# Products of zeros ahead of the first projection, and the first weights in a DMA of their own

## The chip, the cores and the metric

The kernel runs on all 8 NeuronCores of one Trainium2 chip, in two dies of four cores. Each core works on its own inputs and there is no exchange between them. The metric is the device time of the slowest core, in microseconds. A core has a matrix engine (TensorE, PE in the rows; its weight loads are PEld), VectorE (DVE), ScalarE (ACT), GpSimd (POOL) and SyncE (SP). DMAs are issued from the queues of SyncE and ScalarE.

## The reference

One transformer block, post-norm, in f32: attention with 16 heads of depth 8 on x of shape (4, 1024, 128), then a mixture of 8 experts of which the best 2 per token count.

```python
qkv = jnp.einsum('bse,ef->bsf', x, w_qkv)
q, k, v = ...                                  # 16 heads of 8
scores = jnp.einsum('bhsd,bhtd->bhst', q, k) * scale
attn = jax.nn.softmax(scores, axis=-1)
out = jnp.einsum('bhst,bhtd->bhsd', attn, v)
...
x = _layernorm(x + attention(x) @ w_out)
probs = softmax(x @ router_w.T); weights, indices = top_k(probs, 2)
h = silu(gate) * up                            # per expert, 256 wide
x = _layernorm(x + sum of the two experts' outputs, weighted)
```

## The kernel before

Each core takes 512 tokens of one sequence as queries and all 1024 tokens of that sequence as keys. It holds x transposed (xT_sb, 128 features by 1024 tokens) in two halves of 512 columns (BANK). Queries are worked on in 2 groups of 256 tokens (G) and 8 pairs of heads. For every pair, TensorE first multiplies queries by keys once so that VectorE can take each row's maximum (score_max, line 480; find_max, line 875), the maxima go back into the operands as a shift, and then a second product gives the shifted scores that ScalarE exponentiates. The experts follow.

Work is ordered by hand: each engine has its own program, written out in one block per engine, with semaphores between them. TensorE, VectorE and ScalarE run through the same loop over n, which starts at -8; the first maxima belong to n = -8.

The start is a chain of its own. Only the heads of the first depth are needed at first. The columns of w_qkv are laid out on the host so that these 32 columns (SLOTS * D) stand first in the q part and first in the k part. ScalarE issues one DMA for the q and k weights together (w_qk_sb, line 727, semaphore qk_in) and one for a small table of signs (line 728), loads its function table with a first activation (line 730), waits for the weights and copies the 32 columns of each of q and k three times over into w_rows_sb (line 735, rows_spread). SyncE issues the first half of x (line 324), waits for qk_in and for that half, and only then issues the second half (line 327), the v weights and two experts. TensorE multiplies (project, line 445) three times: q into psO, the first half of k into psM, the second half of k into the bank called wide; the third waits for the second half of x. ScalarE lifts each result (line 744), VectorE adds (line 865, lay_first), and the first products for the maxima (line 480) can start. VectorE's first reduction (line 875) comes right after. The remaining columns of q and k are used later, in project_late (line 543), first after the scores of n = -7.

VectorE clears zero_sb, 128x256 in bf16, at its very start (line 858, semaphore zero_ready). TensorE uses it in idle_products (line 455): products of zeros by zeros into psO, 6 at each of the steps n = 0 and n = 1.

Of the kernel before, what the change touches and what calls it, by code (L numbers as in the profile page):

```python
# [27 lines left out]
P = 128  # L28
B, S, E = 4, 1024, 128
H, D = 16, 8  # L30
# [3 lines left out]
G = OWN // GROUPS  # L34
# [21 lines left out]
SLOTS = P // SLOT  # L56
# [4 lines left out]
AHEAD = 8  # L61
TURN_AFTER = 0
IDLE_STEP = 6
IDLE_FROM = 0
LATE_AT = [1, 2, 3, 5, 6]
TURN_OUT = 5
# [94 lines left out]
def post_ln_block(nc, head_rows, xT, xres, w_qkv, w_out, router_t, w13, w2, out):  # L161
    share_scratch = nc.dram_tensor("share_scratch", (GROUPS, NX * GT, P), F32).ap()

    with ExitStack() as ctx:
        def sb(name, shape, dt=F32):
            return ctx.enter_context(nc.sbuf_tensor(name, shape, dt))

        def bank(name, columns=BANK):
            return ctx.enter_context(nc.psum_tensor(name, [P, columns], F32))

        def sem(name):
            return ctx.enter_context(nc.semaphore(name))
# [6 lines left out]
        w_qk_sb = sb("w_qk_sb", [P, 2, E])  # L179
# [12 lines left out]
        zero_sb = sb("zero_sb", [P, IDLE_COLS], BF16)  # L192
# [48 lines left out]
        psO = bank("psO")  # L241
# [3 lines left out]
        y_turned_in = [[psM[:, t * P:(t + 1) * P] for t in range(GT)], [psB[(STEPS - 3 + t) % BUFFERS][:, 0:P] for t in range(GT)]]  # L245

        qk_in, v_in, signs_in = sem("qk_in"), sem("v_in"), sem("signs_in")
        weights_cleared, rows_spread = sem("weights_cleared"), sem("rows_spread")
        x_in = [sem(f"x_in{i}") for i in range(2)]
        weights_in, xres_in = sem("weights_in"), sem("xres_in")  # L250
# [4 lines left out]
        zero_ready = sem("zero_ready")  # L255
# [29 lines left out]
        def late_bank(j):  # L285
            return (psO, psM, psO, psO, psM)[j]
# [151 lines left out]

        @block.tensor
        def _(pe):  # L440
            def project(i):

                _, target, which, half = FIRST[i]
                pe.wait_ge(x_in[half], 16)
                nc.tensor.matmul(target, w_rows_sb[:, which, :], xT_sb[:, half * BANK:(half + 1) * BANK],  # L445
                                 start=True, stop=True).then_inc(projected, 1)

            for i in range(len(FIRST)):
                pe.wait_ge(rows_spread, FIRST[i][2] + 1)
                project(i)  # L450

            def idle_products(count, target, adds=False):

                for _ in range(count):
                    nc.tensor.matmul(target, zero_sb[:, 0:P], zero_sb[:, 0:target.shape[1]], start=not adds, stop=not adds)

            def buffer_free(kind, n):

# [64 lines left out]
            def take_misc(reader, count):  # L523
                if misc_reader:
                    pe.wait_ge(*misc_reader.pop())
                misc_reader.append((reader, count))

            def project_late(j):

                kind, half = LATE[j]  # L530
                if late_bank(j) is psM:
                    take_misc(late_read, j + 1)
                else:
                    pe.wait_ge(*((late_read, 1 if j == 2 else j) if j > 0 else (first_laid, 1)))
                if kind == "v":
                    pe.wait_ge(v_in, 16)
                    pe.wait_ge(x_in[half], 16)
                    tiles = KEY_TILES // 2
                    for u in range(tiles):
                        token = (half * tiles + u) * P  # L540
                        last = nc.tensor.matmul(late_bank(j)[:, u * P:(u + 1) * P], xT_sb[:, token:token + P], w_v_sb[:, :], start=True, stop=True)
                else:
                    last = nc.tensor.matmul(late_bank(j)[:, :], w_qk_sb[:, 0 if kind == "q" else 1, :],
                                            xT_sb[:, half * BANK:(half + 1) * BANK], start=True, stop=True)
                last.then_inc(late_projected, 1)
# [113 lines left out]
            for n in range(-AHEAD, ENTRIES - AHEAD):  # L659
                if n >= 0:  # L660
                    score(n)
                score_max(n + AHEAD)
                if n + AHEAD in LATE_AT:
                    project_late(LATE_AT.index(n + AHEAD))
                if n == IDLE_FROM:
                    pe.wait_ge(zero_ready, 1)
                    pe.wait_ge(late_read, len(LATE))
                if IDLE_FROM <= n < LAG:
                    idle_products(IDLE_STEP, psO[:, 0:G])
                if n >= LAG:  # L670
                    times_v(n - LAG)
                for pg in pair_turned_at(n):
                    if pg == 0:
                        pe.wait_ge(ident_ready, 1)
                    turn_max(pg)
                if PER_QUAD < n < ENTRIES - PER_QUAD and n % PER_QUAD == TURN_OUT:
                    turn_out(n // PER_QUAD - 1)
                if n == AT_TURN:
                    turn_att(0)
                if n == AT_PROJECT:  # L680
                    project_out(0)
# [42 lines left out]

        @block.scalar
        def _(act):
            act.dma_start(w_qk_sb[:, :, :].rearrange("p k c -> p (k c)"), w_qkv[:, 0:2 * E]).then_inc(qk_in, 16)
            act.dma_start(signs_sb[:, :], head_rows).then_inc(signs_in, 16)
            act.wait_ge(zero_ready, 1)
            nc.scalar.activation(unread[:, :], zero_sb[:, 0:1], ACT.Identity)  # L730
            act.wait_ge(weights_cleared, 1)
# [125 lines left out]
        def _(dve):  # L857
# [3 lines left out]
            def lay_first(i):  # L861

                rows, source, _, _ = FIRST[i]
                dve.wait_ge(lifted, i + 1)
                nc.vector.tensor_tensor(rows, source, lift[:, i, :].bitcast(F32), ALU.add).then_inc(first_laid, 1)  # L865
# [274 lines left out]
```

## Time and profile before

| what | us |
|---|---|
| median of 3 runs | 155.9 (155.84 to 155.91) |
| the profiled execution | 155.63 |
| its span on the slowest core (core 0) | 153.8 |
| its span on the fastest core (core 1) | 152.9 |
| TensorE busy, of the span | 141.0 (92%) |
| VectorE busy | 119.9 (78%) |
| ScalarE busy | 99.3 (65%) |
| GpSimd busy | 25.7 (17%) |

The span runs from the first to the last instruction of a core; the time of an execution holds 1.8 us more around it. Busy shares are averages over the whole span. In the page's slices TensorE's first slice (3.8 us) is empty, the second is eight tenths busy.

### The profile page before, as it was taken

The numbers are of one execution on the slowest core, as the hardware profiler recorded it, in microseconds if no ns is written. First come the engines' busy times: TensorE is split into PE (matmuls) and PEld (weight loads), VectorE is DVE, ScalarE is ACT, GpSimd is POOL, SyncE is SP. The second block draws the span as 40 slices with busy tenths as digits, with TensorE's granted clock in tenths as the row PEclk, the third lists the DMA queues.
The fourth block names the chain that finished last, engine by engine and source line by source line (L and its number), as shares of the span: only waits on it lengthen the run. The fifth ranks groups of instructions, "written<-read, shape, count | busy, mean of one in ns | idle before, by whom it ended". The sixth has DMA issues, their size and how long they took to land.

```text
span 153.8 us, 4277 instructions; the slowest of 8 cores (152.9 to 153.8 us)
## 1 busy us (share of the span) xinstructions
PE 141.0 (92%) x1776; PEld 98.2 (64%) x1776; DVE 119.9 (78%) x215; ACT 99.3 (65%) x149; POOL 25.7 (17%) x36
## 2 busy tenths in 40 slices
PE   0798979999999999999999999999999999999960
PEld 0332556555665665655656665677899999999950
DVE  4059989898998989989999999845189895466763
ACT  3345458998998898897888787879732672323100
POOL 7913600320330330230000001010001100001000
PEclk9999999999999999999999999999999999999999
DMA  3571356373173300000000000000090004500011
GB/s 101 110 182 34 77 145 138 86 195 105 31 162 107 103 7 0 5 1 4 1 5 1 4 1 7 0 5 0 6 253 19 6 0 52 223 4 0 0 34 34
DMA packets 6290, 8.64 MB, mean 56 GB/s; under 512 B 992, under 2 KB 3776, under 8 KB 6272
## 3 DMA queue, kind: packets, MB, share of 16 engines
q1 hardware_dynamic: 5888, 7.99, 20.2%
q10 hardware_dynamic: 384, 0.40, 1.1%
q8 instruction: 14, 0.23, 0.6%
q14 instruction: 4, 0.03, 0.1%
HBM read 6.30 MB, written 0.28 MB: 43 GB/s over the span
## 4 chain that ended last, share of the span: by engine, by line
PE 70%; issue 11%; ACT 7%; DVE 4%; DMA 4%; POOL 1%; POOLq 0%; DVEq 0%; ACTq 0%
PE psO L515 19%; PE wide L499 11%; PE wide L480 10%; ACT probs L767 5%; PE psO L655 5%; PE wide L614 5%; PE wide L616 4%; PE wide L615 4%; DMA w_qk_sb<-w_qkv 2%; PE psM L556 2%; DMA KX<-k_parts 2%; DVE maxima L875 2%; PE psM L550 1%; PE psO L445 1%; PE wide L445 1%
## 5 line engine op out<-in xcount | busy, mean ns | idle before, releaser
L875 DVE TENSOR_REDUCE maxima<-wide 128x2 f32<-128x1024 f32 x64 | 77.5, 1222 | 5.7 <-PE wide L480 4.6
L767 ACT ACTIVATE probs<-wide 128x1024 f32<-128x1024 f32 x64 | 65.1, 1023 | 10.5 <-PE wide L499 8.7
L515 PE MATMUL psO<-probs,VX 128*32 128x128 f32 x1024 | 40.4, 278 | 0.0
L480 PE MATMUL wide<-KX,QX 32*128 32x512 f32 x128 | 31.8, 495 | 2.2 <-DMA KX<-k_parts 0.9
L515 PEld LDWEIGHTS psO<-probs,VX 128*32 128x32 f32 x1024 | 24.3, 109 | 13.0 <-issue 11.4
L499 PE MATMUL wide<-QX,KX 32*128 32x256 f32 x256 | 31.0, 325 | 0.0
L499 PEld LDWEIGHTS wide<-QX,KX 32*128 32x128 f32 x256 | 18.7, 183 | 10.3 <-issue 8.6
L835 ACT ACTIVATE silu_sb<-wide 128x512 f32<-128x512 f32 x16 | 9.6, 599 | 17.2 <-PE wide L616 17.1
L614 PE MATMUL wide<-x1T_hi,w_hi 128*128 128x256 f32 x64 | 20.6, 322 | 0.0
L480 PEld LDWEIGHTS wide<-KX,QX 32*128 32x128 f32 x128 | 11.9, 183 | 10.0 <-DVE KX L865 3.0
L616 PE MATMUL wide<-x1T_hi,w_lo 128*128 128x256 f32 x64 | 18.1, 283 | 0.0
L615 PE MATMUL wide<-x1T_lo,w_hi 128*128 128x256 f32 x64 | 18.1, 282 | 0.0
L416 POOL TENSOR_TENSOR w_lo<-w_in,w_hi 128x512 fp32r<-128x512 f32 x8 | 10.2, 1273 | 39.7 <-ACT w_hi L761 39.7
L1038 DVE TENSOR_TENSOR silu_sb<-wide,silu_sb 128x512 f32<-128x512 f32 x16 | 10.9, 689 | 7.5 <-PE wide L616 7.5
L655 PE MATMUL psO<-hT,w_sb 128*128 128x256 f32 x60 | 14.9, 378 | 0.0
L422 POOL TENSOR_TENSOR var<-moment,minus_half 128x2 f32<-128x2 f32 x4 | 2.8, 696 | 65.2 <-DVE moment L923 65.2
L614 PEld LDWEIGHTS wide<-x1T_hi,w_hi 128*128 128x128 f32 x64 | 12.2, 191 | 0.9 <-issue 0.6
L615 PEld LDWEIGHTS wide<-x1T_lo,w_hi 128*128 128x128 f32 x64 | 12.2, 191 | 0.2
L616 PEld LDWEIGHTS wide<-x1T_hi,w_lo 128*128 128x128 f32 x64 | 12.2, 190 | 0.0
L655 PEld LDWEIGHTS psO<-hT,w_sb 128*128 128x128 f32 x60 | 10.5, 190 | 1.0
L1047 DVE TENSOR_TENSOR hT<-silu_sb,share_in 128x512 f32<-128x512 f32 x16 | 11.1, 704 | 0.0
L445 PE MATMUL psO<-xT_sb,w_rows_sb 128*128 128x512 f32 x2 | 2.1, 1140 | 4.8 <-ACT w_rows_sb L735 4.8
(118 smaller groups left out, 108.9 us busy)
## 6 DMA issues: line engine op xcount, KB each, us to landing
w_in<-w SPq DMA_DIRECT2D x8, 256.0 KB, 3.4
share_in<-share_scratch SPq DMA_DIRECT2D x2, 768.0 KB, 5.8
w_sb<-w SPq DMA_DIRECT2D x8, 128.0 KB, 3.6
KX<-k_parts SPq DMA_DIRECT2D x3, 256.0 KB, 4.4
xT_sb<-xT SPq DMA_DIRECT2D x2, 256.0 KB, 3.5
share_in<-share_scratch SPq DMA_DIRECT2D x2, 256.0 KB, 4.3
QX<-q_parts SPq DMA_DIRECT2D x3, 128.0 KB, 2.4
KX<-k_parts ACTq DMA_DIRECT2D x2, 128.0 KB, 2.6
```

What stands on the lines that cost most here:

```text
L416: nc.gpsimd.tensor_tensor(w13_lo[:, e, :], w13_in[:, e % WBUF, :], w13_hi[:, e, :].bitcast(F32), ALU.subtract).then_inc(w_split, 1)
L480: last = nc.tensor.matmul(target[:, head * BANK:(head + 1) * BANK], QX[rows, at, token:token + P], KX[rows, at, half * BANK:(half + 1) * B ...
L499: last = nc.tensor.matmul(target[:, head * BANK + k * G:head * BANK + (k + 1) * G], KX[rows, at, keys], QX[rows, at, g * G:(g + 1) * G], s ...
L515: last = nc.tensor.matmul(psO[at:at + VCOLS, pg % 2 * P:(pg % 2 + 1) * P], VX[:, j * KT + k, 2 * pair + head, :], probs[:, n % PBUF, head ...
L614: nc.tensor.matmul(target, high, high_t, start=True, stop=False)
L615: nc.tensor.matmul(target, high, low_t, start=False, stop=False)
L616: return nc.tensor.matmul(target, low, high_t, start=False, stop=True)
L655: last = nc.tensor.matmul(y_bank, w2_sb[:, e, blk, :], hT[:, f % HBUF, blk, :], start=False, stop=(f in (NX - 1, STEPS - 2) and blk == BLO ...
L767: nc.scalar.activation(probs[:, n % PBUF].rearrange("p h t -> p (h t)"), wide[buffer_of("scores", n)][:, :], ACT.Exp, scale=SCALE).then_in ...
L875: nc.vector.tensor_reduce(maxima[:, pg % 2, half, :, tile], wide[buffer_of("maxima", m)][:, :].rearrange("p (h k) -> p h k", h=2), AX_X, A ...
L1038: nc.vector.tensor_tensor(silu, psB[f % BUFFERS][:, BANK:2 * BANK].rearrange("p (b t) -> p b t", b=BLOCKS), silu, ALU.mult).then_inc(up_us ...
L1047: nc.vector.tensor_tensor(hT[:, f % HBUF], silu_sb[:, f % SILUS], share_in[:, g, e, :].unsqueeze(1).to_broadcast([P, BLOCKS, G]), ALU.mult ...
```

## The change

Fourteen products of zeros are put at the head of TensorE's program. They wait only for zero_ready and write the part of psO that the first projection overwrites. The helper idle_products moves up in the file for it, unchanged. The DMA of the q and k weights becomes two: the first depth's 32 columns of q and of k on ScalarE's queue first, under qk_in, and the other 96 columns of each behind the signs, under a new semaphore, qk_rest_in. The first project_late now waits for both.

```diff
+IDLE_FIRST = 14
...
+        qk_rest_in = sem("qk_rest_in")
...
+            pe.wait_ge(zero_ready, 1)
+            idle_products(IDLE_FIRST, psO[:, 0:G])
             for i in range(len(FIRST)):
                 pe.wait_ge(rows_spread, FIRST[i][2] + 1)
                 project(i)
...
                 else:
+                    if j == 0:
+                        pe.wait_ge(qk_in, 16)
+                        pe.wait_ge(qk_rest_in, 16)
                     last = nc.tensor.matmul(late_bank(j)[:, :], w_qk_sb[:, 0 if kind == "q" else 1, :],
...
-            act.dma_start(w_qk_sb[:, :, :].rearrange("p k c -> p (k c)"), w_qkv[:, 0:2 * E]).then_inc(qk_in, 16)
+            columns = SLOTS * D
+            w_qk = w_qkv[:, 0:2 * E].rearrange("p (k c) -> p k c", k=2)
+            act.dma_start(w_qk_sb[:, :, 0:columns], w_qk[:, :, 0:columns]).then_inc(qk_in, 16)
             act.dma_start(signs_sb[:, :], head_rows).then_inc(signs_in, 16)
+            act.dma_start(w_qk_sb[:, :, columns:], w_qk[:, :, columns:]).then_inc(qk_rest_in, 16)
```

TensorE's program from its head to the first of the late projections, before:

```order
L439 UNCONDITIONAL_BRANCH
L445 MATMUL psO<-xT_sb,w_rows_sb 128x512
L445 MATMUL psM<-xT_sb,w_rows_sb 128x512
L445 MATMUL wide<-xT_sb,w_rows_sb 128x512
L480 MATMUL wide<-KX,QX 128x512 x4
L543 MATMUL psO<-xT_sb,w_qk_sb 128x512
```

The same stretch of TensorE's program now:

```order
L441 UNCONDITIONAL_BRANCH
L446 MATMUL psO<-zero_sb 128x256 x14
L452 MATMUL psO<-xT_sb,w_rows_sb 128x512
L452 MATMUL psM<-xT_sb,w_rows_sb 128x512
L452 MATMUL wide<-xT_sb,w_rows_sb 128x512
L484 MATMUL wide<-KX,QX 128x512 x4
L550 MATMUL psO<-xT_sb,w_qk_sb 128x512
```

The fourteen products of zeros stand ahead of the first projection; behind it nothing has moved, and line 445 is now line 452.

ScalarE's queue from its head to the first lift, before:

```order
L727 DMA w_qk_sb<-w_qkv 128x256
L728 DMA signs_sb<-head_rows 128x4
L730 ACT_TABLE_LOAD
L730 ACTIVATE unread<-zero_sb 128x1
L735 COPY w_rows_sb<-w_qk_sb 128x32x3 x2
L744 ACTIVATE lift<-psO,signs_sb 128x512
```

The same stretch of ScalarE's queue now:

```order
L736 DMA w_qk_sb<-w_qkv 128x2x32
L737 DMA signs_sb<-head_rows 128x4
L738 DMA w_qk_sb<-w_qkv 128x2x96
L740 ACT_TABLE_LOAD
L740 ACTIVATE unread<-zero_sb 128x1
L745 COPY w_rows_sb<-w_qk_sb 128x32x3 x2
L754 ACTIVATE lift<-psO,signs_sb 128x512
```

The table load has one more DMA issue ahead of it, and the weights' copy is fed by the first, smaller DMA.

## Rows read from the trace of the kernel before

**Rows 1.** Spans of the cores, with their mean granted clock.

```profile
core 0: 153.8 us, clock 1.000
core 1: 152.9 us, clock 0.993
...
core 4: 153.8 us, clock 1.000
...
core 6: 153.2 us, clock 0.996
```

**Rows 2.** First reduction over scores, in order of time, of cores 0, 1, 6.

```profile
10.84 1.23 DVE L875 TENSOR_REDUCE maxima<-wide 128x2 f32<-128x1024 f32 x1 [0.74 <-PE wide L480]
...
10.03 1.22 DVE L875 TENSOR_REDUCE maxima<-wide 128x2 f32<-128x1024 f32 x1 [0.59 <-PE wide L480]
...
10.18 1.23 DVE L875 TENSOR_REDUCE maxima<-wide 128x2 f32<-128x1024 f32 x1 [0.60 <-PE wide L480]
```

**Rows 3.** Chain that ended last, core 0, to 13 us: start, length, what.

```profile
0.75 3.62 DMA w_qk_sb<-w_qkv
...
4.46 0.28 ACT w_rows_sb L735
...
4.79 2.07 PE psO L445 x2
6.86 1.71 PE psM L445 x2
8.56 1.71 PE wide L445 x2
10.27 0.55 PE wide L480 x2
...
10.84 1.23 DVE maxima L875
```

**Rows 4.** Rows by tile xT_sb, core 0: min/median/max ns, first and last start.

```profile
L543 PE MATMUL psO<-xT_sb,w_qk_sb x4: 592/644/697, 11.0 to 15.2; 128*128 128x512 f32 x4
...
L445 PE MATMUL psO<-xT_sb,w_rows_sb x2: 1061/1140/1219, 4.8 to 5.8; 128*128 128x512 f32 x2
...
L445 PE MATMUL psM<-xT_sb,w_rows_sb x2: 1061/1061/1061, 6.7 to 7.5; 128*128 128x512 f32 x2
```

**Rows 5.** Core 0 in order of time, products to scores: start, us.

```profile
6.65 1.91 PE L445 MATMUL psM<-xT_sb,w_rows_sb 128*128 128x512 f32 x2
...
8.36 1.92 PE L445 MATMUL wide<-xT_sb,w_rows_sb 128*128 128x512 f32 x2
8.60 0.78 ACT L744 ACTIVATE lift<-psM,signs_sb 128x512 fp32r<-128x512 f32 x1 [0.87 <-PE psM L445]
9.41 0.69 DVE L865 TENSOR_TENSOR KX<-psM,lift 128x512 fp32r<-128x512 f32 x1 [0.95 <-ACT lift L744]
...
10.20 0.83 PE L480 MATMUL wide<-KX,QX 32*128 32x512 f32 x4
...
10.96 1.12 PE L543 MATMUL psO<-xT_sb,w_qk_sb 128*128 128x512 f32 x2
...
12.12 0.59 ACT L756 CAST q_parts<-psO 128x512 fp32r<-128x512 f32 x1 [1.04 <-PE psO L543]
```

**Rows 6.** Core 1 in order of time, the same stretch.

```profile
4.40 2.08 PE L445 MATMUL psO<-xT_sb,w_rows_sb 128*128 128x512 f32 x2 [4.40 <-ACT w_rows_sb L735]
...
7.73 1.02 PE L445 MATMUL wide<-xT_sb,w_rows_sb 128*128 128x512 f32 x2
...
9.49 0.73 PE L480 MATMUL wide<-KX,QX 32*128 32x512 f32 x4 [0.74 <-DVE KX L865]
```

**Rows 7.** Windows of core 0: engines busy, granted clock, DMA share, GB/s.

```profile
core 0: us, PE busy (x) PEld busy (x) DVE busy (x) ACT busy (x) POOL busy (x), PEclk, DMA share, GB/s
2.00:3.00 1.00, 0.00 (x0) 0.00 (x0) 0.88 (x1) 0.99 (x2) 1.00 (x1) 1.00 0.65 209
3.00:4.00 1.00, 0.00 (x0) 0.00 (x0) 0.00 (x0) 0.17 (x1) 1.00 (x1) 1.00 0.56 168
6.00:7.00 1.00, 1.00 (x3) 0.47 (x2) 0.00 (x0) 0.04 (x1) 1.00 (x1) 1.00 0.91 229
12.00:13.00 1.00, 0.37 (x3) 0.18 (x2) 1.00 (x3) 0.88 (x2) 0.00 (x0) 1.00 0.00 0
```

**Rows 8.** Core 0 in order of time, the queues and ScalarE at the start.

```profile
0.74 0.39 SPq L324 DMA_DIRECT2D xT_sb<-xT  x1
0.75 0.39 ACTq L727 DMA_DIRECT2D w_qk_sb<-w_qkv  x1
0.84 0.17 DVE L858 MEMSET zero_sb<- 128x128 uint32 x1 [0.84 <-PEq L1133]
...
1.18 0.46 ACTq L728 DMA_DIRECT2D signs_sb<-head_rows  x1
...
1.67 1.28 ACT L730 ACT_TABLE_LOAD   x1 [1.67 <-PEq L1133]
2.97 0.20 ACT L730 ACTIVATE unread<-zero_sb 128x1 f32<-128x1 bf16 x1
...
4.39 0.34 SPq L327 DMA_DIRECT2D xT_sb<-xT  x1
4.46 0.44 ACT L735 COPY w_rows_sb<-w_qk_sb 128x96 f32<-128x96 f32 x2 [1.29 <-DMA w_qk_sb<-w_qkv]
```

**Rows 9.** Products of zeros now, in time, then by tile (ns).

```profile
21.46 0.83 PE L455 MATMUL psO<-zero_sb 128*128 128x256 bf16 x6
...
L455 PEld LDWEIGHTS psO<-zero_sb x12: 95/98/98, 21.5 to 23.2; 128*128 128x128 bf16 x12
L455 PE MATMUL psO<-zero_sb x12: 272/273/283, 21.5 to 23.3; 128*128 128x256 bf16 x12
```

**Rows 10.** DMA issues, median us from issue to landing, core 0.

```profile
xT_sb<-xT SPq DMA_DIRECT2D x2, 256.0 KB, 3.5
...
w_qk_sb<-w_qkv ACTq DMA_DIRECT2D x1, 128.0 KB, 3.6
...
signs_sb<-head_rows ACTq DMA_DIRECT2D x1, 2.0 KB, 3.4
```

More of the change, by code:

```diff
@@ L440, in _, with idle_products @@
         def _(pe):
+            def idle_products(count, target, adds=False):
+                for _ in range(count):
+                    nc.tensor.matmul(target, zero_sb[:, 0:P], zero_sb[:, 0:target.shape[1]], start=not adds, stop=not adds)
             def project(i):
@@ L450, in _ @@
                 project(i)
-            def idle_products(count, target, adds=False):
-                for _ in range(count):
-                    nc.tensor.matmul(target, zero_sb[:, 0:P], zero_sb[:, 0:target.shape[1]], start=not adds, stop=not adds)
             def buffer_free(kind, n):
```

## The prediction

> **What bounds the kernel now.** I read the cores first. The slowest are core 0 and core 4 with a span of 153.8 us, the fastest is core 1 with 152.9 us [rows 1]. The next question is where they part. The first reduction over scores on VectorE (line 875) starts at 10.84 us on core 0, at 10.03 on core 1 and at 10.18 on core 6 [rows 2]. From there to the end it is 142.96, 142.87 and 143.02 us. So the cores differ by what happens in the first 11 us, and whatever is saved before that reduction comes back one for one at the end, at least down to a start at 10.03 us, which core 1 already shows.
>
> The chain of waits names what fills these 11 us on core 0 [rows 3]: the DMA of the q and k weights, 3.62 us; ScalarE spreading them, 0.28 us; three products on TensorE, 2.07, 1.71 and 1.71 us; then scores and the reduction. TensorE has nothing to do until 4.79 us.
>
> Then I compared equal forms. A record of a 128x512 f32 product lasts 1061 ns in line 445 and 592 to 697 ns in line 543 [rows 4]. On core 1 the pair of the third product takes 1.02 us, on core 0 1.92 us [rows 5, 6]. The granted-clock column cannot be used here: it reads 1.00 at 6 to 7 us and at 12 to 13 us alike [rows 7]. The durations show the lower of the two levels (1.2 GHz) first and the higher (2.4 GHz) later: from one record to the next 0.85 us early (line 445 on core 0, 5.8 to 6.65), 0.43 us late (1.02 - 0.59). The rise comes at a different delay on each core.
>
> **What the three products cost at either level.** I call t the start of the first product and D the time from t to the reduction's start. All at the higher level, from rows of core 0: ScalarE reads the product 1.16 us after its start (10.96 to 12.12); the second product is ready 0.85 later; lift 0.78, a step of 0.03, add 0.69, 0.10 until the scores start [rows 5]; and 0.54 from scores to reduction (9.49 to 10.03 on core 1) [rows 2, 6]. D = 4.15 us. At the lower level the second product is read 3.81 us after t (4.79 to 8.60) instead of 1.16 + 0.85 = 2.01, and since that level is half the other, each microsecond at it between t and the second product's end costs half of one: D = 4.15 + L/2, L being the time at the lower level. Check: core 0 has L = 3.6, so 5.95, and four score records that start slow (0.83 against 0.73, 0.10) make 6.05; the trace has 10.84 - 4.79 = 6.05. Core 1 has D = 10.03 - 4.40 = 5.63, hence L = 2.96: there the clock rose 3.0 us after the first product began. On core 0 it rose early within the four score records, at about 10.4 us, 5.6 us after t.
>
> **The change, part by part.**
>
> *Zeros.* Fourteen products of 128x256 bf16 now stand before the first real one and wait only for zero_sb, cleared at 0.84 + 0.17 = 1.01 us [rows 8]. At the higher level six of them take 0.83 us and one 0.27 [rows 9], so 0.11 from one to the next; at the lower level twice that, 0.22. They run from 1.1 to 1.1 + 14 x 0.22 = 4.2 us, before the weights are spread, so they lie wholly in TensorE's idle time. What they may buy is an earlier rise. No row shows zeros raising the clock. Bounds: nothing, or a delay that counts from 1.1 us as it counted from t. The delays on record are 3.0 to 5.6 us. The slowest core counts, so I take 5.6 and add the pause between the last zero and the first product, 0.34 us: the rise is at 1.1 + 5.6 + 0.34 = 7.05 us on the unluckiest core.
>
> *The first depth's columns ahead.* Before, weights of 128 KB and the first half of x, 256 KB, are in flight together. Weights land at 0.75 + 3.6 = 4.35, x at 0.74 + 3.5 = 4.24 [rows 8, 10]. Now 32 KB come first, in 256 runs of 128 bytes, and 96 KB third. No row has such runs. At best, what must land before the first product falls by 96 KB; at the 377 KB that came in from 2 to 4 us [rows 7] that is 0.51 us earlier. At worst it is as with the signs: 2 KB in 128 short runs on the same queue, issued at 1.18, land 3.4 later at 4.58 [rows 8, 10], 0.23 later than the weights. I take 0.25 us earlier, half of the best: the bytes ahead do fall, but x has to move as before, at the same time, and it lands only 0.11 before the weights now. Then t = 4.79 - 0.25 = 4.54.
>
> A rule speaks against this part. The Trainium skill, page "DMA: Bandwidth & Descriptors", section "Rules for kernel authors", says that small transfers should be merged, since one below 64 KB is mostly overhead. By it the 32 KB would land no earlier than the 128 KB, t would stay at 4.79, the rise would come 0.25 later too, and the sum below would be 10.19 us instead of 9.95: 155.25 us for the time. The landings of 128 KB (3.6) and of 2 KB (3.4) lean to the rule [rows 10].
>
> *A third DMA issue on ScalarE's queue.* It costs one more issue of 0.46 us, like that of the signs [rows 8]. The table load (1.67 to 2.95) and one activation (to 3.17) move behind it, to 3.63. The weights land near 4.1, so it is hidden by 0.4 us, and would cost what the weights came earlier than 3.63.
>
> *Later consumers.* SyncE issues the second half of x after weights and x have landed, at 4.39 [rows 8], now 0.25 earlier; it lands 3.5 later, at about 7.64. TensorE now waits for the last 96 KB at its first product of line 543; issued at 1.64 and landing within 3.6, they are there at 5.3, some 5 us before use. Nothing is to be paid for either.
>
> **The sum.** On the slowest core L = 7.05 - 4.54 = 2.51, D = 4.15 + 1.25 = 5.40, the reduction starts at 9.94 to 9.95 instead of 10.84: 0.89 us less. The third product can start at 7.64 (x) and keeps TensorE until 8.5; scores start at 9.95 - 0.54 = 9.4, so it is late next, 0.9 us behind. The span becomes 9.95 + 142.96 = 152.9 us, the profiled execution 155.63 - 0.89 = 154.74. The median of the runs, 155.9, lies 0.27 above the profiled execution; the same step gives **155.0 us**.
>
> **The rivals.**
>
> 1. *The clock does not rise earlier*, because zeros do not count or because the pause undoes them. For: no row shows that zeros raise it, or that a rise outlasts a pause. Against: no row shows a difference between one kind of product and another. Then only the weights' 0.25 us are left (0 to 0.5): 155.65 us.
>
> 2. *The clock has risen on all cores by the first product.* Then D = 4.15, scores could start at 4.54 + 3.61 = 8.15, but TensorE works in order and the third product holds it until 7.64 + 0.85 = 8.5. With 0.54 the reduction starts at about 9.05: 1.8 us less, 154.1 us. For: core 1's delay of 3.0 us gives a rise at 4.1 us. Against: all eight cores must have it. A middle case, a rise by 5.6 us everywhere, gives D = 4.68 and 154.3 us.
>
> 3. *The saving is absorbed later*, by a transfer with a time of its own: 155.9 us. Against: the three equal remainders of [rows 2] over 0.8 us of shift.
>
> 4. *The zeros hold TensorE past the weights' arrival; slower.* They are harmless as long as one takes less than (4.54 - 1.1) / 14 = 0.25 us. At the higher level the weight load, 98 ns, hides under the product before it [rows 9]. If it doesn't hide at the lower level, one takes 0.22 + 2 x 0.098 = 0.41 us, and the zeros end at 6.9 us. Then t = 6.9, the clock is up or nearly so, and the reduction starts at 6.9 + 4.15 + 0.1 = 11.15, 0.31 later: 156.2 us. Against: six in 0.83 us.
>
> **How the numbers follow.** The forecast, with the slowest core's rise between about 5.6 and 7.6 us and a gain of 0.5 to 1.3 us, has 0.62; rival 1 has 0.15, rival 2 0.13, rival 3 0.05, rival 4 0.05. A measurement of this kernel tells about 0.2%, 0.31 us, from no change. Faster by more: the forecast, rival 2 and a third of rival 1, 0.80. Within it: the rest of rival 1 and rival 3, 0.15. Slower by more: 0.05. The range reaches up to rival 1 with a little left for its weights, 155.7, and down to most of rival 2, 154.2.
>
> **What would show it.** In the profile after: fourteen rows of zeros from about 1.1 to 4.2 us, 0.22 us apart, closer only where the clock rises within them. The first copy of the weights (line 735 before) at 4.2 instead of 4.46 on the slowest core, the first product near 4.5. The pairs of the first product still near 2 us on the slowest core, those of the third near 1.0. The first reduction at 9.95 us or before on every core, and 143 us from there to the end. I am wrong if a core's three products all last as long as now (rival 1), if zeros still run when the weights are spread (rival 4), or if the rest after the first reduction grows beyond 143.1 us (rival 3).

## The result, and the profile after

The changed kernel takes 154.57 us (median; 154.50 to 154.66) beside 155.87 (155.68 to 155.91) for the kernel before on the same chip: a ratio of 0.992, with a 95% interval of 0.9907 to 0.9932. That is 1.30 us less where 0.9 was forecast. In two later sessions the same kernel took 154.86 and 154.60 us. Ratios leave out executions in which cores ran at a lower clock for long; where an experiment itself brought these about, its text says so.

The cores after, span and mean granted clock, which answer to [rows 1]:

```profile
core: us from the first to the last instruction, mean granted TensorE clock
core 0: 152.8 us, clock 0.992
...
core 3: 151.3 us, clock 0.999
core 4: 152.2 us, clock 0.996
```

Every core is faster than its own time before, and the slowest went from 153.8 to 152.8 us. They now differ by 1.5 us, more than before (0.9): the gain is uneven. The chain of waits of core 0 to 13 us (start us, us, what), which answers to [rows 3]:

```profile
0.83 0.18 DVE zero_sb L868
...
1.05 3.17 PE psO L446 x14
4.23 1.94 PE psO L452 x2
6.17 1.39 PE psM L452 x2
...
9.67 1.23 DVE maxima L885
```

The weights' DMA is gone from the chain. The zeros stand in its place and pass into the first product with no gap (on the other cores the gap is 0.07 us at most), and the first reduction starts at 9.67 us instead of 10.84. The same core in order of time (start us, us, engine, line, operation, tiles, count, and in brackets the idle time before and what ended it), which answers to [rows 5, 8]:

```profile
0.75 0.47 ACTq L736 DMA_DIRECT2D w_qk_sb<-w_qkv  x1
...
1.05 3.17 PE L446 MATMUL psO<-zero_sb 128*128 128x256 bf16 x14 [1.05 <-DVE zero_sb L868]
...
1.77 0.46 ACTq L738 DMA_DIRECT2D w_qk_sb<-w_qkv  x1
...
3.55 0.20 ACT L740 ACTIVATE unread<-zero_sb 128x1 f32<-128x1 bf16 x1
3.70 0.34 SPq L329 DMA_DIRECT2D xT_sb<-xT  x1
3.76 0.44 ACT L745 COPY w_rows_sb<-w_qk_sb 128x96 f32<-128x96 f32 x2
...
4.09 2.08 PE L452 MATMUL psO<-xT_sb,w_rows_sb 128*128 128x512 f32 x2
...
5.96 1.58 PE L452 MATMUL psM<-xT_sb,w_rows_sb 128*128 128x512 f32 x2
...
7.37 1.04 PE L452 MATMUL wide<-xT_sb,w_rows_sb 128*128 128x512 f32 x2
```

The first pair still lasts 2.08 us (the lower level, 1.2 GHz), the second 1.58, the third 1.04 (2.4 GHz): the clock rose within the second product, where before all three pairs were slow on this core. The trace also keeps a record of the granted clock, and on each core it begins at the rise (the view by windows reads 1.00 ahead of it, where there is no record): at 10.44 us on core 0 before, at 7.08 now; over the eight cores at 7.47 to 10.50 us before and at 4.33 to 7.08 now. The spreading copy starts 0.01 us behind the activation, without a bracket for the weights' DMA: they had landed already. Core 4 in the same view:

```profile
4.30 1.12 PE L452 MATMUL psO<-xT_sb,w_rows_sb 128*128 128x512 f32 x2
...
5.27 1.02 PE L452 MATMUL psM<-xT_sb,w_rows_sb 128*128 128x512 f32 x2
...
7.54 1.10 PE L452 MATMUL wide<-xT_sb,w_rows_sb 128*128 128x512 f32 x2 [1.25 <-DMA xT_sb<-xT]
...
9.11 1.23 DVE L885 TENSOR_REDUCE maxima<-wide 128x2 f32<-128x1024 f32 x1 [1.28 <-PE wide L484]
```

Here the clock was up almost from the first product on, and the third product then waits 1.25 us for the second half of x. Of the eight cores, 0, 1, 5 and 6 show a slow first pair (2.07 to 2.08 us), the other four a short one (1.12 to 1.44). The first reduction starts at 9.67, 9.62, 8.90, 8.35, 9.11, 9.37, 9.69 and 9.04 us on cores 0 to 7, and from it to the end it is 142.93 to 143.14 us on all of them. The DMA issues of core 0 (KB each, median us from issue to landing), which answer to [rows 10]:

```profile
xT_sb<-xT SPq DMA_DIRECT2D x2, 256.0 KB, 3.1
...
w_qk_sb<-w_qkv ACTq DMA_DIRECT2D x1, 32.0 KB, 2.9
```

The first 32 KB landed at 0.75 + 2.9 = 3.65 us, where the 128 KB had landed at 4.35.

### The profile page after: what moved, and what is told of

The parts are those of the page before. It is cut to its first block, busy times and chain, and to the rows that moved or that the text cites. A ratio compares the mean times of both kernels' runs of the same rounds, so it can differ in the third digit from the quotient of the medians.

```text
span 152.8 us, 4307 instructions; the slowest of 8 cores (151.3 to 152.8 us)
## 1 busy us (share of the span) xinstructions
PE 142.8 (93%) x1790; PEld 99.8 (65%) x1790; DVE 119.9 (78%) x215; ACT 99.2 (65%) x149; POOL 25.7 (17%) x36
## 4 chain that ended last, share of the span: by engine, by line
PE 71%; issue 11%; ACT 7%; DVE 5%; DMA 2%; POOL 1%; POOLq 0%; DVEq 0%
PE psO L519 19%; PE wide L503 11%; PE wide L484 10%; ACT probs L777 5%; PE psO L662 5%; PE wide L621 5%; PE wide L623 4%; PE wide L622 4%; PE psO L446 3%; PE psM L563 2%; DMA KX<-k_parts 2%; DVE maxima L885 2%; PE psM L557 1%; PE psO L452 1%; PE psM L452 1%
## 5 line engine op out<-in xcount | busy, mean ns | idle before, releaser
L446 PE MATMUL psO<-zero_sb 128*128 128x256 bf16 x26 | 4.8, 352 | 1.1 <-DVE zero_sb L868 1.1
```

## The experiments

All are edits of the changed kernel. The theory is the prediction's: zeros count for the clock as real products do, D = 4.15 + L/2, and the earlier weights shift the first product. The kernel before took 155.78, 155.77 and 155.78 us in the three sessions.

### Each part alone

Zeros without the split (the weights come in one DMA again, and the wait for the rest is gone):

```diff
-            act.dma_start(w_qk_sb[:, :, 0:columns], w_qk[:, :, 0:columns]).then_inc(qk_in, 16)
+            act.dma_start(w_qk_sb[:, :, :].rearrange("p k c -> p (k c)"), w_qkv[:, 0:2 * E]).then_inc(qk_in, 16)
             act.dma_start(signs_sb[:, :], head_rows).then_inc(signs_in, 16)
-            act.dma_start(w_qk_sb[:, :, columns:], w_qk[:, :, columns:]).then_inc(qk_rest_in, 16)
...
-                        pe.wait_ge(qk_rest_in, 16)
```

> The zeros stay, the weights come in one DMA of 128 KB as before. Theory (the clock rises some 5.6 to 5.8 us after the first zero at the latest, and each microsecond at the lower level between the first real product and the end of the second costs half): first product at 4.4 to 4.8 us as before, clock up at 7.1 us on the unluckiest core, first reduction at 4.79 + 4.15 + 1.15 = 10.1 us, time 155.0 us, and the low level still gone by the third product. Rival (zeros do nothing, the whole gain is the earlier weights): the three products last as before, the reduction starts at 10.8, time 155.9 us.

Measured: 155.62 us over 12 executions (154.64 to 155.88), ratio 0.9983 (0.9969 to 0.9998): nearly nothing, 0.6 us above what was expected. The profiled execution, at 154.70 us, has all cores early, with first reductions at 8.88 to 9.84 us. But the spans of all executions fall into two heaps: 20 of 96 core executions lie at 153.6 to 154.1 us, the others at 153.0 or less, and none between. Ten of the 12 executions have one to three cores in the upper heap, and the slowest core counts. With t near 4.6 us and no early rise, D = 6.05 and 143 us give 153.65: the upper heap has the time of a core whose clock rose as late as before the change. In the profiled execution the products start at 4.40 to 4.65 us and the zeros end at 4.14 to 4.23, so TensorE idles behind the zeros, 0.17 to 0.42 us. All eight cores of it kept the early rise (3.92 to 6.91 us by the record of the clock); no core of the upper heap was traced, so how long those paused isn't known. After this run I had a new suspicion: that such a pause costs some cores the rise altogether, rather than delaying it by its own length as the prediction had it.

The split without zeros:

```diff
-            pe.wait_ge(zero_ready, 1)
-            idle_products(IDLE_FIRST, psO[:, 0:G])
```

> No zeros at the start; the weights' DMA stays split. Theory: first product at 4.1 to 4.3 us, clock rises as late after it as before, so 6.05 us from the first product to the first reduction on the unluckiest core: reduction at 10.2 to 10.35, time 155.1 to 155.3 us. Rival (the gain is the earlier weights alone): 154.6 us as with both. Rival (zeros alone matter): 155.9 us.

Measured: 155.41 us (155.06 to 155.81), ratio 0.9974 (0.9961 to 0.9987). Core 0 in order of time:

```profile
4.06 0.44 ACT L743 COPY w_rows_sb<-w_qk_sb 128x96 f32<-128x96 f32 x2 [0.30 <-DMA w_qk_sb<-w_qkv]
...
4.38 2.08 PE L452 MATMUL psO<-xT_sb,w_rows_sb 128*128 128x512 f32 x2 [4.38 <-ACT w_rows_sb L743]
...
6.25 1.91 PE L452 MATMUL psM<-xT_sb,w_rows_sb 128*128 128x512 f32 x2
...
7.96 1.91 PE L452 MATMUL wide<-xT_sb,w_rows_sb 128*128 128x512 f32 x2
...
10.63 1.22 DVE L883 TENSOR_REDUCE maxima<-wide 128x2 f32<-128x1024 f32 x1 [0.93 <-PE wide L482]
```

The weights come 0.40 us earlier than in [rows 8] (4.06 instead of 4.46), all three pairs are slow, D is 6.25: the split moves the start and leaves the clock's rise where it was. By the record of the clock it comes at 7.56 to 10.54 us on the eight cores (7.47 to 10.50 before); on core 0 it is 10.51 us, 6.1 us after the first product, later than the 5.6 on which the 10.35 us expected at most for the reduction rested. The two parts alone take 0.17% and 0.26% off; together they take 0.8%. They are worth more together than the sum, and the next runs ask why.

### How many zeros, and the pause behind them

```diff
-IDLE_FIRST = 14
+IDLE_FIRST = 7
```

> Seven products of zeros instead of fourteen: they end near 2.5 us and TensorE pauses 1.5 us before the first product. Theory (on the unluckiest core the rise needs TensorE at work nearly without a pause): the clock rises there as late as without zeros, reduction near 10.3 us, time 155.2 us. Rival (the delay runs from the first zero, whatever happens in between): rise at 7.1 us, time 154.6 us as with fourteen.

Measured: 155.35 us, ratio 0.9967 (0.9955 to 0.9979), the same as without zeros within the intervals. Core 7 in order of time:

```profile
1.05 1.67 PE L446 MATMUL psO<-zero_sb 128*128 128x256 bf16 x7 [1.05 <-DVE zero_sb L868]
...
4.28 2.08 PE L452 MATMUL psO<-xT_sb,w_rows_sb 128*128 128x512 f32 x2 [1.55 <-ACT w_rows_sb L745]
...
6.15 1.91 PE L452 MATMUL psM<-xT_sb,w_rows_sb 128*128 128x512 f32 x2
```

Behind a pause of 1.55 us seven zeros bought nothing: the clock's record has the rise at 7.39 to 9.78 us on the eight cores. Fewer zeros and a pause are changed at once here; the next two runs change the pause. If the pause is what hurts, then 17 zeros with the weights in one DMA (the diff of the zeros alone, and IDLE_FIRST = 17) should cure it:

> Weights in one DMA as before, but seventeen products of zeros, which end at 1.05 + 17 x 0.213 = 4.7 us, when the first product can start. In the run with fourteen zeros and one DMA, 20 of 96 core executions had spans of 153.6 to 154.1 us, as with no zeros at all, and the others at most 153.0. Theory (a pause of 0.4 to 0.6 us between the last zero and the first product costs these cores the early rise): no core above 153.3 us, reduction at most at 10.05 us, time 155.0 us. Rival (the late cores come from the later weights themselves): late cores as often, time 155.6 us.

Measured: 155.18 us, ratio 0.9942 (0.992 to 0.9964). In the profile the first product follows the last zero directly on five cores; on cores 2, 4 and 6, where the clock rose within the zeros, TensorE still pauses 0.19 to 0.27 us. The upper heap is gone: besides one execution in which a core fell in its clock (156.3 us at 0.973) no span is above 153.5 us in 48. It stays 0.2 us above the expected 155.0: in the profile the second half of x lands at 8.81 us on core 0 and holds its first reduction to 10.48. The suspicion held: three more zeros, on otherwise the same kernel, turn -0.16 us into -0.59, each against the kernel before in its own session.

The pause can also be opened again in the changed kernel, by more bytes in flight beside the first weights:

```diff
             sp.dma_start(xT_sb[:, 0:BANK], xT[:, 0:BANK]).then_inc(x_in[0], 16)
+            sp.dma_start(xT_sb[:, BANK:S], xT[:, BANK:S]).then_inc(x_in[1], 16)
             sp.wait_ge(qk_in, 16)
             sp.wait_ge(x_in[0], 16)
-            sp.dma_start(xT_sb[:, BANK:S], xT[:, BANK:S]).then_inc(x_in[1], 16)
```

> The change, with the second half of x issued right behind the first, without waiting for weights and the first half. Theory: cores whose clock rises by the first product no longer wait for that half at the third product (1.25 us on core 4) and gain 0.5 to 0.7 us; the slowest cores are those with a rise near 7 us, where the half was there in time, so the time stays at 154.5 us. Rival (256 KB more in flight delay the first weights by up to 0.5 us, a pause opens behind the zeros): some cores at 153.6 us or more, time 155.3 us.

Measured: 157.03 us over 12 executions (155.48 to 160.31), ratio 1.0003 (0.9986 to 1.002). Six executions, at 157.9 us and more, each have a core whose clock fell later on (the next section shows such a fall), and the ratio is without them: even so the gain is gone altogether. My theory was wrong here and the rival right. Core 2 in order of time:

```profile
1.06 3.17 PE L446 MATMUL psO<-zero_sb 128*128 128x256 bf16 x14 [1.06 <-DVE zero_sb L868]
...
4.46 0.45 ACT L745 COPY w_rows_sb<-w_qk_sb 128x96 f32<-128x96 f32 x2 [0.71 <-DMA w_qk_sb<-w_qkv]
...
4.78 2.08 PE L452 MATMUL psO<-xT_sb,w_rows_sb 128*128 128x512 f32 x2 [0.56 <-ACT w_rows_sb L745]
...
6.65 1.92 PE L452 MATMUL psM<-xT_sb,w_rows_sb 128*128 128x512 f32 x2
...
8.35 1.24 PE L452 MATMUL wide<-xT_sb,w_rows_sb 128*128 128x512 f32 x2
...
10.69 1.22 DVE L885 TENSOR_REDUCE maxima<-wide 128x2 f32<-128x1024 f32 x1 [0.59 <-PE wide L484]
```

With x whole in flight the 32 KB are spread at 4.46, as late as the 128 KB before. TensorE pauses 0.56 us behind the same fourteen zeros, and its first two pairs are slow: the rise comes in the third product, at 8.78 us by the record of the clock, 7.7 us after the zeros began. Here the late rise is seen in the rows. The other seven cores of the same execution paused 0.23 to 0.48 us and kept the early rise (4.11 to 6.26 us); core 3 paused longest of them:

```profile
4.71 1.85 PE L452 MATMUL psO<-xT_sb,w_rows_sb 128*128 128x512 f32 x2 [0.48 <-ACT w_rows_sb L745]
6.39 1.02 PE L452 MATMUL psM<-xT_sb,w_rows_sb 128*128 128x512 f32 x2
```

So among the traced cores with fourteen zeros, the one with the longest pause lost the early rise, and every one that paused 0.48 us or less kept it. Whether the length alone decides can't be told from one core.

### Zeros past the weights' arrival

```diff
-IDLE_FIRST = 14
+IDLE_FIRST = 22
```

> Twenty-two products of zeros: on a core whose clock rises late they end at 1.05 + 22 x 0.213 = 5.74 us, 1.65 us after the weights are spread. Theory: the rise stays at 7.1 us, the first product starts at 5.75, 1.3 us of it at the lower level, reduction at 5.75 + 4.15 + 0.65 = 10.55 us, time 155.45 us: half of the 1.65 us is given back by the clock. Rival (the second half of x, near 7.4 us, is what ends last, so a later first product costs nothing yet): time 154.6 to 154.8 us.

Measured: 155.83 us over 14 executions (155.0 to 158.63), ratio 0.9976 (0.9959 to 0.9992); it is without the six executions at 157.9 us and more, each of which has a core whose clock fell, as shown below. Where nothing else happened the formula held roughly: on core 2 the zeros run up to the first product at 5.72 us, the clock's record has the rise at 6.93, and the reduction starts at 10.35, D = 4.63, where 4.15 + 1.21 / 2 gives 4.76. The formula's 4.15 is 0.13 us too long: on core 3, whose clock was up before the first product, D is 8.89 - 4.87 = 4.02. What had been in no expectation is core 3 of the profiled execution, 156.8 us at a mean clock of 0.948. Its windows (stretch and length, busy us and count of PE, PEld, DVE, ACT, POOL, granted clock, DMA share, GB/s), then its TensorE in order of time:

```profile
6.00:8.00 2.00, 1.62 (x4) 0.30 (x2) 1.09 (x2) 1.88 (x3) 1.94 (x10) 1.00 0.80 158
8.00:10.00 2.00, 1.66 (x6) 0.59 (x6) 1.40 (x2) 0.44 (x1) 0.27 (x5) 1.00 1.02 147
10.00:12.00 2.00, 1.37 (x4) 0.79 (x4) 2.00 (x4) 1.07 (x2) 0.61 (x1) 0.70 0.38 121
12.00:14.00 2.00, 2.00 (x4) 0.28 (x2) 0.97 (x1) 0.40 (x1) 0.67 (x1) 0.50 0.31 82
...
20.00:22.00 2.00, 2.00 (x9) 1.56 (x9) 1.19 (x1) 0.59 (x1) 0.00 (x0) 0.50 0.77 192
...
26.00:28.00 2.00, 2.00 (x30) 1.21 (x27) 1.76 (x3) 1.82 (x2) 0.00 (x0) 1.00 0.34 77
```

```profile
6.59 1.04 PE L452 MATMUL wide<-xT_sb,w_rows_sb 128*128 128x512 f32 x2
8.34 0.73 PE L484 MATMUL wide<-KX,QX 32*128 32x512 f32 x4 [0.72 <-DVE KX L875]
9.00 1.13 PE L550 MATMUL psO<-xT_sb,w_qk_sb 128*128 128x512 f32 x2
10.76 0.80 PE L484 MATMUL wide<-KX,QX 32*128 32x512 f32 x2 [0.63 <-DVE KX L875]
11.49 2.08 PE L550 MATMUL psM<-xT_sb,w_qk_sb 128*128 128x512 f32 x2
```

The clock was up before the first product, so the three products were done by 7.6 us. Then TensorE waited 0.72 us for the lift and add, later 0.63, and at the end of this second gap, at 10.78 us, the granted clock fell to 0.50 and stayed there for more than ten microseconds: line 550's pair takes 2.08 us instead of 1.13. From the first reduction to the end this core needs 147.9 us instead of 143.0. Core executions with a mean clock of 0.983 or less were 16 of 112 here, 14 of 96 with x issued at once, and none of 120 in the change.

If the gap ahead of the scores is what lets the clock fall, six zeros in it should prevent that:

```diff
+            idle_products(6, wide[buffer_of("maxima", 0)][:, 0:G])
```

> Twenty-two zeros at the start as in the run before, and six more products of zeros between the third product and the first scores. With 22 zeros alone, 7 of 14 executions had a core whose clock fell again (mean clock 0.982 or less, span 153.9 to 156.8 us); in the profile it fell at 10.8 us on core 3 and 11.9 us on core 1, after 4 us in which TensorE was at work for little more than half of the time. Theory (the gap between the third product and the scores, in which TensorE has nothing, lets the clock fall on cores that rose early): no core with a mean clock under 0.985, slowest core set by the late first product again, 155.2 us. Rival (the long row of zeros itself brings the fall): as many fallen cores as before.

Measured: 155.21 us (155.11 to 155.37), ratio 0.9962 (0.9948 to 0.9976), and no core of 56 below 0.989: as expected. (By the bound of 0.982 in the expectation, nine of the 14 executions without the bridge had such a core, not seven.) That the bridge is what took the falls away isn't shown. It ran in another session, without a run of 22 zeros alone beside it, and there the second half of x landed at 7.0 to 8.1 us on the eight cores of the profile, where the two cores that fell had it at 6.4 and 6.7. Six of the eight cores waited 0.28 to 1.30 us for x at the third product; of the run without the bridge one core did, and it didn't fall. A late x, too, closes the gap ahead of the scores, since the wait then stands ahead of the third product. Nor can that gap be the whole cause: core 2 of the run without the bridge has the same gap of 0.74 us and kept its clock. The bridge doesn't make 22 zeros better than 14.

### What is late next: the rest of the weights, and x

The third issue on ScalarE's queue, put behind the two copies:

```diff
-            act.dma_start(w_qk_sb[:, :, columns:], w_qk[:, :, columns:]).then_inc(qk_rest_in, 16)
             act.wait_ge(zero_ready, 1)
...
+            act.dma_start(w_qk_sb[:, :, columns:], w_qk[:, :, columns:]).then_inc(qk_rest_in, 16)
```

> The change, with the DMA of the other 96 columns issued behind ScalarE's two copies instead of ahead of the table load. Theory: the copies start when the weights land, 0.05 to 0.1 us earlier on the cores where they now follow the activation without a wait; the zeros end at 4.03 us, so the first product gains no more than 0.1 us and the time 0.05 us: 154.5 us. Rival (the third DMA issue is the last thing that holds the start): 154.2 us.

Measured: 154.69 us (154.51 to 155.47), ratio 0.9936 (0.9914 to 0.9959), beside 154.86 for the change in the same session. The copies start at 3.65 to 3.93 us on the eight cores, beside 3.86 to 4.05 in the change of that session and 3.76 to 3.98 in the first: about the 0.1 us expected. What the issue costs in time lies within the intervals.

The second half of x issued as soon as VectorE has cleared QX, at 2.9 us instead of 3.7 to 3.9, with six zeros ahead of the scores and then without them:

```diff
+            sp.wait_ge(q_cleared, 1)
+            sp.dma_start(xT_sb[:, BANK:S], xT[:, BANK:S]).then_inc(x_in[1], 16)
             sp.wait_ge(qk_in, 16)
             sp.wait_ge(x_in[0], 16)
-            sp.dma_start(xT_sb[:, BANK:S], xT[:, BANK:S]).then_inc(x_in[1], 16)
...
+            idle_products(6, wide[buffer_of("maxima", 0)][:, 0:G])
```

> The change; the second half of x is issued at 2.9 us (after VectorE's clearing of QX) instead of near 3.8, when the first weights have mostly come in; and six products of zeros between the third product and the scores. Theory: x is there at 6.5 us, cores that rose early reach the reduction at 8.5 to 8.7 us instead of 9.0 to 9.6, the slowest remain those that rise near 7 us (9.65), no core falls: 154.5 us, without the executions of 154.9 that were set by late halves of x. Rival (more in flight delays the first weights as with x at once): cores at 153.6 us and more, 155.3 us.

> The same early second half of x without the six zeros. Theory: the third product is done at 7.4 us on early cores, TensorE then waits until the scores, and the clock falls again on some of them: executions with a core at mean clock 0.982 or less and 153.4 us or more, some above 156 us. Rival (the falls with x at once came from the late weights, not from the gap): no such core, 154.5 us.

Measured: 155.25 us with the bridge, ratio 0.9965 (0.9948 to 0.9982), and 154.88 without, ratio 0.9936 (0.9913 to 0.996), with one core of 48 fallen (155.5 us at 0.963). Neither beats the change. The first was expected at 154.5 us, with x there at 6.5; its time is that of its rival (155.3), though the profile shows other reasons than late weights. Core 1 with the bridge, in order of time:

```profile
2.91 0.34 SPq L328 DMA_DIRECT2D xT_sb<-xT  x1
...
8.35 1.10 PE L453 MATMUL wide<-xT_sb,w_rows_sb 128*128 128x512 f32 x2 [1.46 <-DMA xT_sb<-xT]
...
9.28 0.82 PE L447 MATMUL wide<-zero_sb 128*128 128x256 bf16 x6
...
10.03 0.73 PE L486 MATMUL wide<-KX,QX 32*128 32x512 f32 x4
```

On this core x, issued about 1 us earlier, still comes late: the third product starts at 8.35 us, and the bridge, which stands behind it, holds the scores until 10.03. Over the eight cores x landed at 6.3 to 8.2 us with the bridge (mean 7.3) and at 6.4 to 8.2 without (mean 7.1), beside 7.1 to 8.7 in the change of the same session (mean 7.7) and 6.35 to 7.72 in the first (mean 7.2). So an issue 1 us earlier brought x forward by 0.4 to 0.6 us at the mean, within one session; sessions differ by as much.

### The change again

The same kernel in both later sessions, without an edit:

> The change itself, beside the others, to see how its executions spread. Theory: every core of every execution at 153.0 us or less, time 154.6 us. Rival (cores with a late rise or with a clock that falls again turn up in this one too, only more rarely than with 22 zeros or with one DMA): single executions of 155.4 us or more.

> The change once more, beside these three: 154.5 to 155.0 us, all cores at 153.3 us or less, no core under a mean clock of 0.985.

Measured: 154.86 us, ratio 0.9931 (0.9911 to 0.9951), and 154.60, ratio 0.9923 (0.9901 to 0.9945). Over all three sessions the change's 15 executions lie between 154.11 and 155.17 us. Two bounds were missed, narrowly: single cores reached 153.2 us in the second session (153.0 expected) and 153.4 in the third (153.3). The slowest of these executions was profiled; its core 4 took 153.4 us:

```profile
4.50 2.08 PE L452 MATMUL psO<-xT_sb,w_rows_sb 128*128 128x512 f32 x2 [0.27 <-ACT w_rows_sb L745]
...
6.36 1.11 PE L452 MATMUL psM<-xT_sb,w_rows_sb 128*128 128x512 f32 x2
...
8.79 1.10 PE L452 MATMUL wide<-xT_sb,w_rows_sb 128*128 128x512 f32 x2 [1.32 <-DMA xT_sb<-xT]
```

The rise came in time, though TensorE had paused 0.27 us, but x, issued at 4.11 us, landed 4.6 us later and held the third product until 8.79 us. On this core it is x that bounds the kernel next; its reduction starts at 10.36 us.

## Why the prediction came out, and where its steps were off

*The zeros raise the clock, by their own time:* right. The prediction counted 5.6 us from 1.1 and added a pause of 0.34, which put the rise on the unluckiest core at 7.05 us; the clock's record has it at 7.08 on core 0. That this is so close is luck, since the two terms behind it were both off: the pause isn't there, and the delay alone is 6.0 us instead of 5.6. The split alone, which leaves the rise at 7.56 to 10.54 us, against 4.33 to 7.08 with the zeros, shows that the zeros do it.

*The pause adds its own length:* this step was wrong. On core 2 with x at once, a pause of 0.56 us went with a rise 7.7 us after the zeros began, where 5.6 + 0.56 would give 6.2, while the cores of that execution that paused 0.48 us or less rose within 5.2 us. With the weights in one DMA, 20 of 96 core executions were as late as if there had been no zeros, and the others kept the rise. Rival 1, "the pause undoes them", is what happens there, core by core. In the change it was not met: the split leaves pauses of 0.27 us at most in its three profiles, and all 24 traced cores rose early.

*The first depth's columns come 0.25 us earlier:* the mis-sized term, as far as core 0 goes. There they landed 0.70 us earlier (3.65 instead of 4.35) and the copy started at 3.76 instead of 4.46; over the eight cores its mean start went from 4.24 to 3.86. The sum bears this out: t is 4.09 instead of 4.54, 0.45 less; with the rise at 7.08 L is 2.99, 0.48 longer, which costs half of it, 0.24; so the reduction should start at 9.74 instead of 9.95, and the trace has 9.67. My lower bound, the landing of the 2 KB of signs, drew the estimate to half of the best case, and the best case (0.51) was passed on core 0. But core 0 had the latest weights of all cores before, and the first profile is the best of three: in the later ones the copy starts at 3.93 and 4.00 us on average, 0.31 and 0.24 earlier than before, and on the slowest core of the last one t is 4.50. At the mean of the cores, then, the term is 0.24 to 0.38 us, and the 0.25 was close. The rule of the Trainium skill that spoke against this part (page "DMA: Bandwidth & Descriptors", section "Rules for kernel authors") says that a transfer under 64 KB is mostly overhead, and this agrees: a quarter of the bytes still took 2.9 us from issue to landing, against 3.6 [rows 10]. What I concluded from it, that the small piece would land no earlier, did not hold.

*The table load hides with 0.4 us to spare:* wrong in its margin, without a price. With the weights at 3.65 the activation, which ends at 3.75, is later than they are on core 0, by 0.1 us. Putting the third issue behind the copies gained nothing beyond the intervals.

*The third product is late next, 0.9 us behind:* right for the slowest core of the profile, too generous for the others. Where the clock rose early (cores 2, 4 and 7) the third product waits 0.94 to 1.25 us for x, as rival 2 had it: there the gain ends at a reduction near 9 us. In the change's slowest execution x was what ended last, and that nothing is to be paid for it was wrong there: it landed at 8.7 us instead of 7.64, and the reduction came 0.41 us behind the forecast 9.95.

*The rest after the first reduction stays:* right to 0.2 us. It was 142.96 us on core 0 and is 143.14; the others lie from 142.93 to 143.13. Core 0's is past the 143.1 named as the sign of rival 3, by 0.04 us. Rival 3 and rival 4 did not come about: the reduction's gain shows in full at the end but for 0.18 us, and the fourteen zeros take 3.17 us, 0.22 each.

*From the profiled execution to the median:* the sum gave 154.74 for the profiled execution and the profile has 154.60. I then added 0.27 us, by which the median of the kernel before lay above its profiled execution. After the change the median, 154.57, lies 0.03 below it. Of the 0.43 us between forecast and median, 0.14 is the weights' term less the longer rest, and 0.29 or so this addition: cores that rise at different times make each execution's slowest core a draw, and one profiled execution is not where the median is.

*Left open:* whether the length of the pause alone decides if a core loses its early rise (one such core was traced), and why, with the gap ahead of the scores alike, the clock falls on some cores and not on others. The runs give how often each happened, and no more.

## What to carry to other kernels

Idle time of TensorE at a kernel's start can be filled with products that nobody reads so that the clock rises sooner, but they must reach up to the first real product: here zeros with a pause behind them, 0.17 to 0.42 us in the one profile, were worth 0.16 us, the earlier weights 0.37, and both together 0.9 to 1.3. Size such a filler to end where the first operand lands in the unluckiest core, then look for the next gap behind it, since an engine that is done earlier waits there longer. And judge such a change by the spans of all cores over many executions: a single profile of the zeros alone (154.70 us) would have passed for a success that 10 of 12 executions did not have.

## What the runs showed of the hardware that I had not expected

- The clock fell again behind short gaps: on core 3 with 22 zeros TensorE stood still 0.72 and 0.63 us in the 3.2 us ahead of it, and the granted clock went to 0.50 at 10.78 us and was there still at 20 to 22, for 147.9 us instead of 143.0 from the first reduction on. With six more zeros in the gap of 0.72 us, and a later x, no core of 56 was below 0.989; which of the two did it isn't shown.
- The early rise may be lost altogether behind a short pause: with fourteen zeros, at 8.78 us behind a pause of 0.56 us, at 7.04 us or before behind pauses of up to 0.48. The spans fall into two clear heaps, 153.0 us and less or 153.6 us and more, in the same kernel.
- A second transfer of 256 KB put in flight at 1.19 us held back the 32 KB issued ahead of it on another queue: they were spread at 4.13 to 4.46 us instead of 3.86 to 4.05 in the same session. Issued at 2.91 us, about 1 us earlier than in the change, it landed 0.4 to 0.6 us earlier on average.
